# A four-layer graph network on one core: the second layer's edge loop turned round, and the last layer's merge with its additions two groups behind

### Which function is being tuned?

```python
# second layer, over all edges
e = s_src[src] + s_tgt[tgt]
e = jnp.where(e >= 0, e, NEG_SLOPE * e)
m = jax.ops.segment_max(e, tgt, num_segments=n)
ex = jnp.exp(e - m[tgt])
denom = jax.ops.segment_sum(ex, tgt, num_segments=n)
alpha = ex / (denom[tgt] + 1e-16)
msgs = h[src] * alpha[:, :, None]
out = jax.ops.segment_sum(msgs, tgt, num_segments=n)
...
# fourth layer, for each head
w = jnp.exp(e1 - jnp.max(e1))
pooled = jax.ops.segment_sum(w[:, None] * feats[col], row, num_segments=n)
row_sum = jax.ops.segment_sum(w, row, num_segments=n) + 1e-10
return pooled / row_sum[:, None]
```

### What does the change do?

In the second layer VectorE's order becomes: messages of group n, the three additions of group n-1, lookup one-hot of group n+2, scores and merge one-hot of group n+1. Messages are two instructions of three chunks each instead of six; the three parts of the looked-up scores are summed by one reduction; the scores wait once for a whole group's gathers; the clamp at zero is gone, and unused slots point at an extra row of zeros with very negative scores, which the setup writes. In the last merge messages and one-hots are made in halves of two chunks, and the additions of group n-2 stand between them. The hunks of the setup are left out here, as is the handling of the first and last groups.

```diff
@@ gat_messages, gpsimd
-                    pool.wait_ge(s_md, c - 2 * GC1 + 1)
+                    pool.wait_ge(s_md, 2 * (n - 2) + k // 3 + 1)
                     pool.wait_ge(s_ma, HB * (c - 2 * GC1 + 1))
                 pool.indirect_dma_start(out=G[:, n % 2, k, :], out_offset=None, in_=T["gat_src"],
-                                        in_offset=bass.IndirectOffsetOnAxis(ap=IX[:, c:c + 1], axis=0)).then_inc(s_g[n % 2][k], 16)
+                                        in_offset=bass.IndirectOffsetOnAxis(ap=IX[:, c:c + 1], axis=0)).then_inc(s_g[n % 2], 16)
@@ gat_messages, vector
-                rows = PS[3][:, 512 * h:512 * h + GC1 * RW].rearrange("p (k j w) -> p k j w", k=GC1, j=PARTS)
-                ch(dve.tensor_copy(R[:, :, :], rows[:, :, 0, :]))
-                ch(dve.tensor_tensor(R[:, :, :], R[:, :, :], rows[:, :, 1, :], ALU.add))
-                ch(dve.tensor_tensor(R[:, :, :], R[:, :, :], rows[:, :, 2, :], ALU.add))
+                rows = PS[3][:, 512 * h:512 * h + GC1 * RW].rearrange("p (k j w) -> p k w j", k=GC1, j=PARTS)
+                ch(dve.tensor_reduce(R[:, :, :], rows, AX.X, ALU.add))
                 dve.sem_inc(s_rused, 1)
-                for k in range(GC1):
-                    dve.wait_ge(s_g[h][k], 16 * (turn + 1))
+                dve.wait_ge(s_g[h], 16 * GC1 * (turn + 1))
...
-                ch(dve.tensor_tensor(E[:, 0, :, :], E[:, 1, :, :], R[:, :, HEADS:], ALU.subtract))
-                dve.tensor_scalar(X[:, h, :, :], E[:, 0, :, :], 0.0, None, ALU.min).then_inc(s_e, 1)
+                dve.tensor_tensor(X[:, h, :, :], E[:, 1, :, :], R[:, :, HEADS:], ALU.subtract).then_inc(s_e, 1)
...
-            def messages(n, h, ks):
+            def messages(n, h):
                 dve.wait_ge(s_x, n + 1)
                 dve.sem_inc(s_taken, 1)
-                for k in ks:
-                    o, x = message(h, k, 0)
-                    dve.tensor_tensor(o.rearrange("p (h o) -> p h o", h=HB), x.rearrange("p (h o) -> p h o", h=HB),
-                                      M[:, h, k, 0, GB:].unsqueeze(2).broadcast_to([P, HB, HID]), ALU.mult).then_inc(s_md, 1)
-
-            def group(n, h, turn, after, ahead):
-                if ahead:
-                    onehot(n + 1, 1 - h, turn + h)
-                scores(n, h, turn)
-                if after:
-                    tiles = tiles_of(n - 1)
-                    add(n - 1, 0, tiles[0])
-                same(n, h)
-                if after:
-                    add(n - 1, 1, tiles[1])
-                messages(n, h, range(2))
-                if after:
-                    add(n - 1, 2, tiles[2])
-                messages(n, h, range(2, GC1))
+                for k in (slice(0, 3), slice(3, GC1)):
+                    dve.tensor_tensor(M[:, h, k, 0, 0:GB].rearrange("p k (h o) -> p k h o", h=HB),
+                                      G[:, h, k, 0:GB].rearrange("p k (h o) -> p k h o", h=HB),
+                                      M[:, h, k, 0, GB:].unsqueeze(3).broadcast_to([P, 3, HB, HID]), ALU.mult).then_inc(s_md, 1)
+
+            def ahead(n, h, turn):
+                scores(n, h, turn)
+                same(n, h)
...
+            def group(n, h, turn):
+                messages(n, h)
+                tiles = tiles_of(n - 1)
+                for q in range(NQ1):
+                    add(n - 1, q, tiles[q])
+                if not (isinstance(n, int) and n == NG1 - 2):
+                    onehot(n + 2, h, turn + 1)
+                ahead(n + 1, 1 - h, turn + h)
@@ gat_messages, tensor
-                    pe.wait_ge(s_md, GC1 * n + k + 1)
+                    pe.wait_ge(s_md, 2 * n + k // 3 + 1)
@@ att_merge, vector
-            def same(n, h):
-                dve.tensor_tensor(S[:, h, :, :], K["iof"][:, :].unsqueeze(1).broadcast_to([P, RING, P]),
-                                  LC[:, bass.ds(n * RING, RING)].unsqueeze(2).broadcast_to([P, RING, P]), ALU.is_equal).then_inc(s_s, 1)
-
-            def messages(n, h, turn):
+            def same(n, h, ks):
+                dve.wait_ge(s_mg, RING * (n + 1))
+                dve.sem_inc(s_taken, 1)
+                dve.tensor_tensor(S[:, h, ks, :], K["iof"][:, :].unsqueeze(1).broadcast_to([P, RING // 2, P]),
+                                  LC[:, bass.ds(n * RING + ks.start, RING // 2)].unsqueeze(2).broadcast_to([P, RING // 2, P]),
+                                  ALU.is_equal).then_inc(s_s, 1)
+
+            def messages(n, h, turn, ks):
...
+            A2, B2 = slice(0, RING // 2), slice(RING // 2, RING)
+
+            def group(n, h, turn, last=False):
+                messages(n, h, turn, A2)
+                tiles = tiles_of(n - 2)
+                add(n - 2, h, 0, tiles[0])
+                messages(n, h, turn, B2)
+                add(n - 2, h, 1, tiles[1])
+                if not last:
+                    same(n + 1, 1 - h, A2)
+                add(n - 2, h, 2, tiles[2])
+                if not last:
+                    same(n + 1, 1 - h, B2)
+                add(n - 2, h, 3, tiles[3])
...
-                for n, h, turn in ((2 * it + 1, 1, it), (2 * it + 2, 0, it + 1)):
-                    messages(n, h, turn)
-                    adds(n - 1, 1 - h)
-                    same(n + 1, 1 - h)
...
@@ att_merge, tensor
-                pe.wait_ge(s_s, n + 1)
-                pe.wait_ge(s_md, n + 1)
                 for k in range(RING):
+                    pe.wait_ge(s_s, 2 * n + k // 2 + 1)
+                    pe.wait_ge(s_md, 2 * n + k // 2 + 1)
```

More of the change, by code:

```diff
@@ L137, in gnn_kernel @@
         "tab2": dram("tab2", [NP, 2 * F2], F16),
-        "gat_src": dram("gat_src", [NP, GW], F32),
+        "gat_src": dram("gat_src", [NP + 1, GW], F32),
         "list1": dram("list1", [P * SLOT1, 4], F32),
@@ L216, in setup @@
     s_fill = sem("su_fill")
-    with nc.sbuf_tensor("zeros", [P, 26 * 128], F32) as Z, nc.sbuf_tensor("su_list", [P, SLOT1, 4], F32) as LZ, \
+    with nc.sbuf_tensor("zeros", [P, 26 * 128], F32) as Z, nc.sbuf_tensor("su_list", [P, SLOTS, 4], F32) as LZ, nc.sbuf_tensor("su_list1", [P, SLOT1, 4], F32) as LZ1, \
+            nc.sbuf_tensor("su_none", [1, GW], F32) as NO, \
             nc.Block() as block:
@@ L224, in _ @@
             dve.memset(LZ[:, :, 1:3], -1.0).then_inc(s_fill, 1)
+            ch(dve.memset(LZ1[:, :, :], -1.0))
+            dve.memset(LZ1[:, :, 0], float(NP)).then_inc(s_fill, 1)
+            ch(dve.memset(NO[:, :], 0.0))
+            dve.memset(NO[:, GH:], -FARAWAY).then_inc(s_fill, 1)
             dve.memset(K["ones"][:, :], 1.0)
@@ L258, in _ @@
             sp.wait_ge(s_in, 48)
-            sp.wait_ge(s_fill, 1)
-            sp.dma_start(T["list3"].rearrange("(p c) w -> p c w", p=P), LZ[:, 0:SLOTS, :]).then_inc(s_z, 16)
-            sp.dma_start(T["list1"].rearrange("(p c) w -> p c w", p=P), LZ[:, :, :]).then_inc(s_z, 16)
+            sp.wait_ge(s_fill, 3)
+            sp.dma_start(T["list3"].rearrange("(p c) w -> p c w", p=P), LZ[:, :, :]).then_inc(s_z, 16)
+            sp.dma_start(T["list1"].rearrange("(p c) w -> p c w", p=P), LZ1[:, :, :]).then_inc(s_z, 16)
+            sp.dma_start(T["gat_src"][NP:, :], NO[:, :]).then_inc(s_z, 16)
             sp.wait_ge(s_zero, 1)
-            n = 2
+            n = 3
             cz = T["counts"][0:NP * NP, :].rearrange("(t p n) a -> t p (n a)", p=P, n=NP)
@@ L814, in _ @@
                              row_bc(A["L1_gnn_a"].rearrange("h o -> (h o)"))).then_inc(s_w, 16)
-                rows = T["gat_src"].rearrange("(j t p) w -> j p t w", t=ST, p=P)
+                rows = T["gat_src"][0:NP, :].rearrange("(j t p) w -> j p t w", t=ST, p=P)
                 def store(j, h, turn):
@@ L1063, in gat_messages @@
     s_lo = [n_(f"lo{h}") for h in range(2)]
-    s_g = [[n_(f"in{h}{k}") for k in range(GC1)] for h in range(2)]
+    s_g = [n_(f"in{h}") for h in range(2)]
     RW = PARTS * 2 * HEADS
@@ L1154, in group @@
+            def ahead(n, h, turn):
                 scores(n, h, turn)
-                if after:
-                    tiles = tiles_of(n - 1)
-                    add(n - 1, 0, tiles[0])
                 same(n, h)
-                if after:
-                    add(n - 1, 1, tiles[1])
-                messages(n, h, range(2))
-                if after:
-                    add(n - 1, 2, tiles[2])
-                messages(n, h, range(2, GC1))
-            onehot(0, 0, 0)
-            group(0, 0, 0, False, True)
@@ L1168, in _ @@
-            ch.reset()
-            with dve.Fori(0, NG1 // 2 - 1) as it:
-                group(2 * it + 1, 1, it, True, True)
-                group(2 * it + 2, 0, it + 1, True, True)
-                ch.reset()
[L1173 to L1176, removed]
+            onehot(0, 0, 0)
+            onehot(1, 1, 0)
+            ahead(0, 0, 0)
+            messages(0, 0)
@@ new lines, in _ @@
+            onehot(2, 0, 1)
+            ahead(1, 1, 0)
+            ch.reset()
+            def group(n, h, turn):
[6 more added lines that the diff above has]
```

(45 more changed lines are left out.)

### Where does the old version spend its time?

The page is one execution under the profiler, slowest core; times in us unless marked ns, Lnnn a source line. Parts: engine busy times, 40 slices in busy tenths (PEclk is TensorE's granted clock), DMA queues, the critical chain, the costliest instruction groups (busy, mean ns, idle before and its releaser), DMA issues. The chain is left out here.

```text
span 6599.2 us, 90101 instructions
## 1 busy us (share of the span) xinstructions
PE 3681.0 (56%) x24239; PEld 2648.1 (40%) x24240; DVE 3514.5 (53%) x5907; ACT 1671.8 (25%) x7012; POOL 2321.5 (35%) x2087
## 2 busy tenths in 40 slices
PE   1111111679764111057777787999988766654553
PEld 1111100457542111045655555666656534433432
DVE  3444438443353999967775342222223377776665
ACT  0000001111111111057774000000002376765442
POOL 3777760546520000056661243333210055552000
PEclk9999999989887555578888898999999877777886
DMA  6333320223313111066663333222121299995333
GB/s 215 57 64 57 60 18 1 86 82 113 89 34 139 30 30 25 20 176 192 193 191 64 110 100 107 67 86 77 51 81 37 74 307 316 312 305 190 114 115 115
DMA packets 530151, 741.72 MB, mean 112 GB/s; under 512 B 195389, under 2 KB 425545, under 8 KB 529030
## 3 DMA queue, kind: packets, MB, share of 16 engines
q1 hardware_dynamic: 286550, 400.05, 19.0%
q0 software_dynamic: 156544, 306.91, 17.3%
q10 hardware_dynamic: 86960, 33.59, 1.9%
HBM read 618.64 MB, written 121.48 MB: 112 GB/s over the span
## 5 line engine op out<-in xcount | busy, mean ns | idle before, releaser
L1092 POOL DMA_INDIRECT ge_g<-gat_src,ge_ix x444 | 420.5, 947 | 1222.0 <-PEq L1197 950.0
L373 POOL DMA_INDIRECT counts<-val,idx x392 | 650.0, 1658 | 232.4 <-issue 130.0
L558 PE MATMUL ps<-dc_c,dg_tab 128*128 128x384 f16 x2500 | 693.8, 330 | 49.6 <-DMA dg_tab<-tab 41.5
L559 PE MATMUL ps<-dc_c,dg_tab 128*128 128x256 f16 x2500 | 686.5, 275 | 0.0
L994 DVE CUSTOM_DVE_ANT_0 gm_junk<-gm_ab,gm_mask 128x3200 bf16<-128x3200 f32 x200 | 684.5, 3488 | 0.0
L1969 POOL DMA_INDIRECT as_c<-att_col,ae_ix x416 | 422.3, 1015 | 676.4 <-POOLq L123 347.7
L2045 PE MATMUL ps<-ae_rt,as_st 128*128 x2496 | 456.0, 352 | 304.5 <-DVE as_y L1990 258.4
L1219 PE MATMUL ps<-ge_m,ge_s 128*128 128x260 f32 x1776 | 496.9, 446 | 185.4 <-ACT ge_m L1190 180.3
L2024 ACT ACTIVATE as_j<-as_y 128x129 f32<-128x129 f32 x1664 | 493.7, 298 | 231.2 <-DVE as_y L1997 228.0
L352 PE MATMUL ps<-ones,same 128*128 128x1 bf16 x3136 | 124.6, 165 | 762.9 <-DVEq L323 762.9
L1398 POOL DMA_INDIRECT list<-rec,addr x392 | 387.2, 988 | 422.0 <-POOLq L123 235.2
(11 more groups left out here) (314 smaller groups left out, 6831.1 us busy)
## 6 DMA issues: line engine op xcount, KB each, us to landing
gin_c<-counts SPq DMA_DIRECT2D x75, 800.0 KB
dc_c<-counts SPq DMA_DIRECT2D x75, 800.0 KB, 4.7
spill<-as_c SPq DMA_DIRECT2D x208, 256.0 KB, 5.8
aw_f<-spill SPq DMA_DIRECT2D x104, 512.0 KB
rows<-src_row SPq DMA_DIRECT2D x49, 512.0 KB, 4.2
rows<-dst_row SPq DMA_DIRECT2D x49, 512.0 KB, 5.2
counts<-zeros SPq DMA_DIRECT2D x25, 800.0 KB, 14.9
gm_c<-counts ACTq DMA_DIRECT2D x25, 800.0 KB, 4.8
```

The lines of the kernel that those rows point to most:

```text
L373: pool.indirect_dma_start(out=T["counts"], out_offset=bass.IndirectOffsetOnAxis(ap=IX[:, h, k:k + 1], axis=0), in_=VA[:, h, k:k + 1], in_o ...
L558: pe.matmul(ps[:, 0:HALF], w, C[:, q, s % ST, 0:HALF], start=first, stop=end, skip_group_check=True)
L559: m = pe.matmul(ps[:, 512:512 + REST], w, C[:, q, s % ST, HALF:SW], start=first, stop=end, skip_group_check=True)
L1092: pool.indirect_dma_start(out=G[:, n % 2, k, :], out_offset=None, in_=T["gat_src"], in_offset=bass.IndirectOffsetOnAxis(ap=IX[:, c:c + 1], ...
```

### What were the times without the change?

| | before |
|---|---|
| median of 3 runs | 6609.76 us (6605.99 to 6614.65) |
| profiled execution: time, span | 6601.2 us, 6599.2 us |
| busy PE / VectorE / ScalarE / GpSimd over the span | 56% / 53% / 25% / 35% |
| second layer's merge matmuls, first to last start | 2844.1 to 3535.8 us |
| 2850 to 3540 us: VectorE, PE, ScalarE, GpSimd busy | 492.34, 503.88, 488.72, 404.91 of 690 us |
| last merge's matmuls, first to last start | 6052.6 to 6519.7 us |
| 6060 to 6520 us: VectorE, PE, ScalarE busy | 293.72, 262.57, 224.90 of 460 us |

### What did the forecast say?

It took VectorE's instruction stream to bound the second layer's edge stage. From 6610 us, saving 1.1 us over 74 groups (about 80 us) and 20 us in the last merge, less 2 us of setup, gave 6512 us, range 6455 to 6565.

### Did it help?

Change in run time: -1.3%.

The kernel takes 6529.7 us (median of 4 runs, 6516.0 to 6533.7) against 6612.2 us before: a ratio of 0.9872, 95% interval 0.9855 to 0.9889, faster by 73 to 96 us. The forecast was 6512 us.

The account below looks back on a forecast made before the run.

Parts of the forecast that it names:

- The register load: Second layer's edge stage: loading three tile numbers idles VectorE 1.74 us before each group's first addition; messages cover perhaps 0.8 us.
- the step that failed: Second layer after the change: VectorE at about 8.3 us a group, above a floor of 7.5 us from GpSimd's gathers.
- VectorE's stream: Second layer's edge stage: VectorE's instructions bound, and come to about 8.3 us a group after the change.
- GpSimd's floor: Second layer's edge stage: six gathers, 0.95 us busy and 0.30 idle each, floor GpSimd at 7.5 us a group.
- The last merge: Last merge, 104 groups of 4.5 us: the change leaves about 0.2 us of saving a group, or 20 us.
- The mis-sized term: Last merge: the 0.83 us idle for registers grows by some 0.2 us, since only half a message covers it.
- The 0.3 us that cutting the operations in two was to cost: Last merge: cutting four half-size operations out of two adds about 0.3 us a group.
- The additions in a row: Second layer's edge stage: three additions stand together, each waiting for the last, costing about 0.23 us twice a group.
- VectorE's wait for the exponential: Second layer's edge stage: the exponential gets less cover, costing some 0.4 us a group.
- The setup's 2 us: Setup: the change makes it cost 2 us more.
- The forecast's way to a slower kernel: Second layer: merge bounds, 24 matmuls at 446 ns, 10.7 us a group, plus row lookups; about 6720 us; chance of slower 0.04.

### Why was the forecast right, and where its sum was not?

**The main cause.** The kernel gained 73 to 96 us because VectorE's instruction stream set the pace of the second layer's edge loop, at 9.35 us a group, and the change shortened it twice over: cheaper instructions, and a register load moved behind the messages. The loop fell from 691.9 to 616.5 us, 75.4 of the 84.9 us by which the profiled span shrank. With the old order and only the cheaper instructions it took 620.5 us, with the new order and the old instructions 640.9. With VectorE's register loads taken out of the old kernel altogether, and nothing else changed, it took 586.1.

**The register load: right, though the trace names another cause.** The forecast took the 1.74 us of idle ahead of the first addition for the load of three tile numbers, though the trace names TensorE's merge as what ended it. With a fixed tile in place of the loaded numbers that idle vanished, and VectorE's waits for merged columns went from 78.8 us to 0.4. Behind the messages the load leaves 0.37 us in the open. The forecast had about 0.8 us of it covered; 1.4 was.

**What bounds afterwards: the step that failed.** The forecast kept VectorE as the bound after the change, at 8.3 us a group, with GpSimd's six gathers as a floor of 7.5 us. The loop came to 616.5 / 74 = 8.33 us, but the sizes of the two were the other way round. GpSimd never waits longer than the 0.3 us between two gathers, and a gather takes 1.078 us, so six cost 6 x (1.078 + 0.305) = 8.30 us. With the sixth gather of each group left out the loop fell to 574.7 us, 7.77 us a group. With VectorE's register loads removed from the changed kernel it stayed at 619.8 us, and VectorE only waited longer for gathered rows. Two wrong terms, VectorE's stream taken at least half a microsecond too long (mostly the register load, better covered than forecast) and GpSimd's floor 0.8 too low, gave nearly the right total: the second layer was forecast at 80 us and gave 75. That they came to the same 8.3 us a group is luck.

**Why the gains don't add.** The order alone saved 51.0 us, the instructions alone 71.4, both 75.4. Either one alone left GpSimd waits of over 2 us; together they ran into GpSimd. On top of the instructions the order was worth 4 us in this loop, which is less than one stage varies from execution to execution: the same last merge took 452.1 to 462.3 us in five kernels. So the runs don't show that it added anything there.

**Why the gathers got longer.** The floor was worked out from the 0.95 us of the old kernel. In the changed one 130 of 425 gathers took over 1.0 us (1 of 428 before). Each of the 130 started while VectorE was already running an instruction of 768 columns with two SBUF inputs, a message or the merge one-hot, and ended 0.81 to 0.82 us after that instruction did: by these times the gather is held until it ends. Gathers beside the additions, which read one input from PSUM, took 0.95. The data rate is not it: the old order with the same wide messages moved the same 217 GB/s and had 0.975 us gathers. Nor is it the width: in that kernel 132 gathers had a wide message start 0.2 us or more after them, and they took 0.95 us. The width sets only how long a gather that starts inside is held. With the messages cut into six narrow ones 153 of 425 gathers still took over 1.0 us, 96 of them behind a narrow message, and the mean came to 1.038 us; the loop took 605.6, although VectorE's own work grew. Without register loads in either kernel the old loop took 586.1 us and the changed one 619.8, with gathers of 0.99 and 1.08 us, so with the loads out of the way the change costs time. The Trainium skill, "SBUF — State Buffer", section "Who interferes with whom", says that a VectorE instruction with two SBUF inputs contends with a GpSimd instruction that reads SBUF, and not with one that only writes it. The trace agrees, 1.65 us against 0.95, if a gather counts as one that reads SBUF, where its indices lie; no run here shows that it does.

**The last merge: right in sign, too large.** The forecast was 20 us; the profiled merge fell by 5.4 us, from 467.2 to 461.8, and the five kernels that ran the changed merge took 452.1 to 462.3 us against one profiled execution of the old one, so 5 to 15 us. The mis-sized term is the register load: only half of the messages stand ahead of it now, and its idle grew from 0.83 and 1.10 us in alternating groups to 1.42 and 1.56, by about 0.5 and not by 0.2. With a new idle of 0.25 us ahead of the messages of every second group, that ate most of what the three removed idles of 0.23 us gave. The 0.3 us that cutting the operations in two was to cost didn't show: VectorE was busy 2.87 us a group before and 2.84 after. Without register loads the old and the new merge take the same, 352.7 and 352.5 us, and in both ScalarE then waits for loaded features (108 and 79 of 335 us); so the load held both back, and the runs don't show whether the interleave would help once another engine sets the pace.

**The smaller terms.** The additions in a row stand 0.24 us apart, as forecast. VectorE's wait for the exponential came to 31.9 us over 64 groups, 1.0 us in every second one, 0.5 on average, forecast 0.4. The setup's 2 us are below what these runs resolve: kernels with the new setup began the loop at 2839.3 to 2847.5 us, the two with the old one at 2844.1 and 2844.5. The forecast's way to a slower kernel, TensorE's merge as the bound at 10.7 us a group, did not come: TensorE's granted clock, on average over the loop, rose from 0.86 to 0.90 of full speed, and the mean matmul fell from 446 to 424 ns. Its price was too high as well, since 24 times 446 ns adds up durations that overlap; in the kernel before 24 matmuls in a row took 7.21 us.

### What carries over to other kernels?

When a change shortens the engine that sets the pace, work out the next engine's floor with the overlaps that the change will make, not with its durations at the old pace: here GpSimd's gathers went from 0.95 to 1.08 us and took the pace, because more of them started while VectorE was running an instruction that held them up. What counts there is which instruction is running when a gather starts, and not only what each costs. Put a register load behind the longest instruction that needs none of its values, and test a suspected load with a constant in its place before building a schedule around it. Try each half of a change alone: here one half had 71 of the 75 us. And compare a difference of a few microseconds with what a stage of the same code varies by.

### What did the runs show of the hardware?

- Loading tile numbers into VectorE's registers left 1.4 to 2.0 us of idle where little was queued ahead of it, 0.83 to 1.10 behind some 1.3 us of one-hots and messages in the old last merge, and 0.4 or less behind some 2 us of messages. In the trace this idle carries the name of whatever semaphore came last, often TensorE's.
- Without register loads, and with a fixed address, four additions in a row take 2.10 us; with loaded addresses they start 0.65 us apart. The runs don't separate the load from the addressing.
- A GpSimd gather costs 0.95 us and 0.30 between. One that starts while VectorE is running an instruction with two SBUF inputs ends 0.82 us after that instruction, where that is later than its own 0.95 us, and so takes up to 0.8 us longer (1.71 us at most in the changed kernel); one that such an instruction joins 0.2 us later or more keeps its 0.95. The lookup one-hot (bf16, one input) holds a gather in the same way: with the old order and the new instructions one that started inside it took 1.11 us. The additions, with one input from PSUM, don't.
- The Trainium skill, "Perfetto Trace Analysis", section "GPSIMD Engine Instruction", advises timing by the distance from one start to the next: here it agrees with the spans, 3202.34 to 3204.29 us for the slow gather, 1.95 us, against 1.25 for the next.
- Whether a gather is held through the reading of its indices or through the writing of its descriptors was not tried, and neither was an order in which gathers start clear of these instructions.
